# Two graph-attention layers over 128 graphs: layer 1's attention product moves ahead of layer 2's on TensorE

**Profiler page.** The page is one execution under the profiler, slowest core; times in us unless marked ns, Lnnn a source line. Parts: engine busy times, 40 slices in busy tenths (PEclk is TensorE's granted clock), DMA queues, the critical chain, the costliest instruction groups (busy, mean ns, idle before and its releaser), DMA issues.

```text
span 2495.2 us, 57734 instructions
## 1 busy us (share of the span) xinstructions
PE 2384.6 (96%) x17280; PEld 2306.3 (92%) x17280; DVE 1826.1 (73%) x4738; ACT 1787.6 (72%) x4750; POOL 1640.9 (66%) x1545
## 2 busy tenths in 40 slices
PE   4999999999999999999999999999999999999994
PEld 3999999999999999999999999999999999999983
DVE  7677777777777777777777777777777777777773
ACT  3577777777777777777777777777777777777773
POOL 2666666666666666666666666766666666666751
PEclk7999999999999999999999999999999999999997
DMA  5344334333343343333334333434334433334331
GB/s 173 103 126 130 119 125 130 121 123 121 126 126 124 123 126 126 121 126 125 123 125 128 119 126 124 126 123 130 124 124 126 125 122 126 121 123 127 123 102 48
DMA packets 310727, 305.92 MB, mean 123 GB/s; under 512 B 28945, under 2 KB 209169, under 8 KB 310417
## 3 DMA queue, kind: packets, MB, share of 16 engines
q1 hardware_dynamic: 310416, 302.22, 38.2%
HBM read 201.06 MB, written 101.06 MB: 121 GB/s over the span
## 4 chain that ended last, share of the span: by engine, by line
POOL 50%; issue 47%; DVE 1%; POOLq 1%; ACT 0%; DMA 0%; SPq 0%; ACTq 0%
POOL xl_lo L1063 12%; POOL xt_lo L1005 6%; POOL y L1030 6%; POOL x_lo L1047 6%; POOL p_n L984 5%; POOL x_b L997 4%; POOL mask L1018 3%; POOL z L1011 2%; POOL p_lo L1055 2%; POOL mask L1022 1%; POOLq L172 1%; POOL z L1038 1%; DVE y L765 1%; POOL z L991 1%; DVE lr L765 0%
## 5 line engine op out<-in xcount | busy, mean ns | idle before, releaser
L376 PE MATMUL pair<-w_hi,ht_hi 128*128 128x258 f32 x2048 | 423.4, 288 | 1.3 <-DVE ht_lo L822 1.3
L376 PE MATMUL pair<-w_hi,ht_lo 128*128 128x258 f32 x2048 | 414.2, 284 | 0.0
L376 PE MATMUL pair<-w_lo,ht_hi 128*128 128x258 f32 x2048 | 413.5, 284 | 0.0
L376 PE MATMUL wide<-w_hi,xt_hi 128*128 128x344 f32 x1536 | 340.6, 330 | 32.6 <-DVE w_lo L748 11.8
L1038 POOL TENSOR_TENSOR z<-rows,mask 128x512 f32<-128x512 f32 x128 | 149.4, 1168 | 304.6 <-DMA rows<-att_d 304.6
L376 PE MATMUL wide<-w_lo,xt_hi 128*128 128x344 f32 x1536 | 330.5, 323 | 0.0
L1063 POOL TENSOR_TENSOR xl_lo<-xl,xl_hi 128x1024 fp32r<-128x1024 f32 x128 | 308.0, 2406 | 34.2 <-ACT xl_hi L571 34.1
L376 PE MATMUL wide<-w_hi,xt_lo 128*128 128x344 f32 x1536 | 329.7, 322 | 0.0
L376 PEld LDWEIGHTS pair<-w_hi,ht_hi 128*128 128x128 f32 x2048 | 318.4, 190 | 1.9 <-DVE x_lo L837 1.9
L376 PEld LDWEIGHTS pair<-w_hi,ht_lo 128*128 128x128 f32 x2048 | 318.8, 190 | 0.0
L376 PEld LDWEIGHTS pair<-w_lo,ht_hi 128*128 128x128 f32 x2048 | 318.2, 190 | 0.0
(11 more groups left out here) (112 smaller groups left out, 6510.7 us busy)
## 6 DMA issues: line engine op xcount, KB each, us to landing
xt<-in_x_t SPq DMA_DIRECT2D x128, 256.0 KB, 3.7
rows<-att_d SPq DMA_DIRECT2D x128, 256.0 KB, 3.4
p_d<-z SPq DMA_DIRECT2D x128, 256.0 KB, 3.7
x_in<-in_x SPq DMA_DIRECT2D x128, 256.0 KB, 3.9
p_t<-p_d SPq DMA_DIRECT2D x128, 256.0 KB, 2.8
x_d<-x_blocks SPq DMA_DIRECT2D x128, 256.0 KB, 2.0
x_t<-x_d SPq DMA_DIRECT2D x128, 256.0 KB, 2.8
out<-res SPq DMA_DIRECT2D x128, 256.0 KB, 3.1
```

What stands on the lines that cost most here:

```text
L376: mm = pe.matmul(d, lhs[a], rhs[b](ch), start=(k == 0 and n == 0), stop=(k == kts - 1 and n == 2), skip_group_check=True)
```

**Old kernel.**

| | before |
|---|---|
| median of three runs | 2490.14 us |
| profiled execution | 2496.99 us, span 2495.2 us |
| PE, PEld | 2384.6 us (96%), 2306.3 us (92%) |
| DVE, ACT, POOL | 1826.1, 1787.6, 1640.9 us |
| PE in 1000 to 1400 us | 393.91 of 400 us, granted clock 1.00 |

**Task.**

```python
def gat_layer(x, mask, W, a_src, a_dst, bias, concat):
    xl = (x @ W).reshape(B, N, H, F)
    asrc = jnp.einsum('bnhf,hf->bnh', xl, a_src)
    adst = jnp.einsum('bnhf,hf->bnh', xl, a_dst)
    e = jax.nn.leaky_relu(asrc[:, :, None, :] + adst[:, None, :, :], 0.2)
    e = jnp.where(mask[..., None], e, -1e9)
    attn = jax.nn.softmax(e, axis=1)
    out = jnp.einsum('bsdh,bshf->bdhf', attn, xl)
    ...                                  # heads side by side, or their mean
    return out + bias
h = jax.nn.elu(gat_layer(x, mask, W1, ..., concat=True))    # layer 1
x = _layernorm(x + gat_layer(h, mask, W2, ..., concat=False))  # layer 2
Wh = x @ W                                                   # layer 3
e = jnp.where(adj > 0, _leaky((Wh @ a1)[:, :, None] + (Wh @ a2)[:, None, :]), -9e15)
x = _layernorm(x + _leaky(jnp.einsum('bij,bjf->bif', jax.nn.softmax(e, axis=1), Wh)))
```

**Patch.** In TensorE's list for a step the calls of `av1(i - 1)` and `av2(i - 3)` change places. Their operations, their waits and the lists of the other engines stay as they are.

```diff
                 xw3_high(i - 4, [2, 3])
                 xw3_low(i - 4)
+                av1(i - 1)
                 av2(i - 3)
-                av1(i - 1)
                 hw2(i - 2, [2, 3, 4, 5, 6, 7])
```

**Estimate beforehand.** The prediction took a once-per-step chain over ScalarE, VectorE, GpSimd and DMA to bound the kernel, with TensorE also nearly full. A later residual would add 6 to 13 us, the filled gap nothing: 2498 us, range 2470 to 2518.

**After the run.** Run time stayed within half a per cent, up by 0.42%.

The kernel became slower: 2501.84 us (2498.72 to 2504.08) against 2490.14 us (2488.51 to 2492.89) for the kernel before in the same comparison, a ratio of 1.0042 with a 95% interval of 1.0027 to 1.0057.

What follows compares the result with a forecast made beforehand.

Steps and rivals of the forecast that it cites:

- The chain comes round once per step: Across ScalarE, VectorE, GpSimd and DMA: a chain runs around once per step and is as long as a step.
- 43 waits of ScalarE for statistics: Behind VectorE's residual: ScalarE waits for the statistics in every step, 42.4 us in 43 waits.
- The slack was just spent: At VectorE's residual: layer 2's attention ends 1.1 to 1.3 us later, so the residual's slack is spent entirely.
- The loss of 0.05 to 0.1 us a step: At VectorE's residual: starting 0.05 to 0.1 us later lengthens the chain as much each step, 6 to 13 us in all.
- Little new wait for layer 1's low half: Layer 1's last four matmuls need GpSimd's low half, ended at 1210.11; the first eight run to about 1210.15, little new wait.
- The filled gap is worth nothing: Ahead of layer 2's attention: filling TensorE's 0.14 us a step, at most 18 us, doesn't shorten a chain without TensorE.
- The rival: TensorE itself sets the step, the filled 0.14 us comes off each of 128 steps, near 2472 us; chance of faster 0.32.

**Why the prediction was right.**

**The main cause.** Layer 2's attention ends later on TensorE, VectorE's residual therefore begins later, and a chain of ScalarE, VectorE, GpSimd and DMA work that comes round once per step hands most of that on to every following step. Counted from ScalarE's split of layer 1's probabilities, the residual began at 3.476 us before the change and at 3.585 us after it, 0.109 us late on average, and the kernel lost 11.7 us, 0.09 us in each of 128 steps. With TensorE's order left alone and only the residual held back until layer 1's attention was done (0.28 us late), the kernel lost 26.8 us, 0.21 us a step. With 2.16 us of other matmuls in front of layer 2's attention the residual was 0.70 us late and the kernel lost 71.7 us, 0.56 us a step. In this order the three gave 0.84, 0.75 and 0.80 us of loss per us of lateness; the interval of the first (1.0027 to 1.0057) allows 0.5 to 1.0. Two further kernels lost more than their lateness explains (below, what stays open), so lateness is shown to cost time, but that it makes up the whole of the 11.7 us is not shown.

**The chain comes round once per step: right.** In the step read before the change, 18.84 us from one split of layer 1's probabilities to the next, each link of the chain began within 0.1 us of the end of the one before it, two DMA transfers (7.0 us) apart; so it fills the step. The prediction's 43 waits of ScalarE for statistics are two per step, though, and only one of the two stands behind the residual; the other, for layer 3's statistics, stands ahead of it.

**The slack was just spent: right.** The prediction put layer 2's attention 1.1 to 1.3 us later and said that the 1.2 us in hand before the residual would be used up. The mean distance from layer 2's last matmul to the residual fell from 1.194 to 0.040 us; with the 0.109 us by which the residual moved, the attention came 1.194 - 0.040 + 0.109 = 1.26 us later.

**The loss of 0.05 to 0.1 us a step: it came out, in part by luck.** Forecast were 6 to 13 us, with 2498 us as the likeliest time; measured were 11.7 us and 2501.84 us. But the lateness of 0.05 to 0.1 us does not follow from the prediction's own times: they end layer 2's attention near 1211.5, just before the residual's old start at 1211.58, which makes no lateness at all. Those times put the attention's end 1211.5 - 1208.11 = 3.39 us behind the split of layer 1's probabilities; measured were 3.585 - 0.040 = 3.545 us, and without these 0.15 us more the residual would not have been late. Not all lateness came through either. In about seven steps of ten (93 of 108 with the residual 0.70 us late) layer 1's leaky ReLU followed straight on the statistics, and such a step took 18.47 us before, 18.74 us with the residual held back by 0.28 us and 19.20 us with it 0.70 us late; in all the others the leaky ReLU waited for its scores from GpSimd, and they took 19.27, 19.29 and 19.49 us (one trace each).

**Little new wait for layer 1's low half: right.** The last four matmuls of layer 1's attention waited for GpSimd in 3 of some 21 steps, 0.6 us in all in 400 us.

**The filled gap is worth nothing: right.** The prediction laid the gap ahead of layer 2's attention to the low half that VectorE makes. The profile names ScalarE's high half for most of it (1.9 of 3.1 us), but the first matmul began 0.21 to 0.22 us behind the end of VectorE's low half in 20 of 22 steps, which bears the prediction out. TensorE's idle 3.1 us in 22 steps went to 0.0, and TensorE waited instead at the transposes at the start of the next step: its weight loads there stood idle 21 times for 11.4 us, where it had been 6 times and 4.6 us. The rival, that the gap of 0.14 us a step comes off the time, fell with a kernel that fills the gap with the eight high matmuls alone and leaves the residual at 3.475 us: it took 2499.9 us against 2494.73 us, a ratio of 1.0017 (1.0008 to 1.0026), and not 18 us less. The Trainium skill's "Perfetto Trace Analysis", section "Optimization Strategy", advises finding the gaps on the engine one optimizes for and making what blocks it start sooner or finish faster. The change did neither, it put other work into the gap. TensorE was busy 96% of the span, its gap was closed, and the time rose by 0.42%: here the gap on the busiest engine was the shadow of a chain that this engine isn't on.

**The steady steps and not the ends.** With the new order only in the steps in which every engine repeats the same list (5 to 127 of 133) the kernel lost as much as with it everywhere (ratio 1.0045, 1.0031 to 1.0059); with it outside those steps alone the ratio was 1.0008 (0.9997 to 1.0020).

**What stays open.** Two kernels that put other matmuls in front of layer 2's attention were slower than their lateness explains. With layer 1's eight high matmuls ahead there was no lateness, and 4 to 5 us were lost all the same. With two slices of layer 2's feature product ahead the residual was 0.066 us late, at most 8.4 us in 128 steps, and 14.3 us were lost. In the trace of the first the mean step was 18.705 us against 18.711 us before, so the steady steps show nothing of it there. In the trace of the second, 40 of 110 steps were of the kind that waits for GpSimd's scores, against 33 of 110 before. A second, smaller effect may be part of the measured change as well, and then lateness made little more than half of it; what it is was not tried.

**What to carry to other kernels.**

When all engines are nearly full, look for the chain that comes round once per step, and count how long each result lies ready before its reader takes it. Work moved in front of such a result does not delay its reader up to that slack (here 1.2 us); beyond it, most of each further tenth of a microsecond was paid in every step. Even within the slack the move was not free here: 0.7 us of it used cost 4 to 5 us, for a reason that stays open. Closing a gap on the busiest engine pays only if what the chain waits for then comes earlier; here the engine just waited at the next semaphore.

**What the runs showed of the hardware.**

VectorE took up the residual 0.04 us after the modelled end of the last matmul that it waited for, both after the change (layer 2's attention) and with the residual held back (layer 1's), on average over the steady steps. The other way, layer 2's first matmul began 0.21 to 0.22 us after VectorE's low half had ended, in 20 of 22 steps before the change. The true ends of the matmuls are not recorded, so the first of the two figures is not a cost of the handover.

The steady steps are less regular than the fixed lists of work suggest. Before the change, 77 of 110 steps had layer 1's leaky ReLU straight behind the statistics and took 18.47 us on average; the other 33 took 19.27 us. After it, 80 such steps took 18.55 us and the other 31 took 19.10 us. One profile before and one after therefore did not show the change where it arises: the mean steady step was 18.711 us before and 18.702 us after, while the timed runs differed by 11.7 us. The 7.1 us between the two spans lie outside those steps, 4.0 us ahead of the 11th residual and 3.9 us behind the 123rd, and the profiled execution before was itself 6.9 us above its median (2496.99 against 2490.14 us).
